# VectorE's two folds of a finished batch placed around the next batch's first maximum

**Trace summary.** How to read it: one execution, slowest core, us unless ns; L and a number is a source line. 1 busy time by engine, 2 the same in 40 slices (tenths; PEclk the granted TensorE clock), 3 DMA queues, 4 the chain that set the end, 5 groups by cost and what they waited for, 6 DMA issues and landing times.

```text
span 733.2 us, 16069 instructions
## 1 busy us (share of the span) xinstructions
PE 624.2 (85%) x4419; PEld 431.9 (59%) x4419; DVE 604.8 (82%) x713; ACT 561.8 (77%) x1194; POOL 401.7 (55%) x561
## 2 busy tenths in 40 slices
PE   4888888889888798987988878887989879888984
PEld 3556665666665566665666656555666656665663
DVE  3898799887999779997899959997799969999674
ACT  4887788876888778887988858887788879888540
POOL 3488678446555446653555664554466634556511
PEclk9698899887999979999999989999899999999655
DMA  7522200000000000000000000000000000000000
GB/s 218 189 98 75 80 22 23 10 14 23 24 23 24 17 7 22 21 22 23 15 21 8 22 23 21 22 22 16 7 22 21 22 23 18 8 0 4 4 4 7
DMA packets 20104, 22.80 MB, mean 31 GB/s; under 512 B 3412, under 2 KB 11732, under 8 KB 20052
## 3 DMA queue, kind: packets, MB, share of 16 engines
q1 hardware_dynamic: 20052, 22.26, 10.0%
HBM read 20.15 MB, written 2.10 MB: 30 GB/s over the span
## 4 chain that ended last, share of the span: by engine, by line
PE 46%; issue 20%; ACT 18%; DVE 10%; ACTq 1%; POOL 0%; DVEq 0%; POOLq 0%
PE ps_main L407 14%; PE ps_a L376 9%; PE ps_hot L363 7%; ACT hot L503 7%; DVE acc L650 6%; PE ps_b L432 4%; DVE best L662 3%; ACT tableT L509 3%; ACT parts L537 3%; PE ps_b L428 2%; PE ps_b L429 2%; PE ps_a L357 2%; PE ps_b L350 2%; PE ps_b L388 1%; ACT y_sq L555 1%
## 5 line engine op out<-in xcount | busy, mean ns | idle before, releaser
L650 DVE TENSOR_TENSOR acc<-ps_main,acc 128x1024 f32<-128x1024 f32 x384 | 468.2, 1219 | 102.9 <-PE ps_main L407 74.4
L503 ACT ACTIVATE hot<-ps_hot,hot_bias 128x512 fp32r<-128x512 f32 x416 | 285.5, 699 | 12.1 <-PE ps_hot L363 11.8
L407 PE MATMUL ps_main<-hot,tableT 64*128 64x256 f32 x1664 | 222.4, 348 | 22.0 <-DVE acc L650 20.6
L407 PEld LDWEIGHTS ps_main<-hot,tableT 64*128 64x128 f32 x1664 | 133.4, 198 | 113.0 <-issue 59.1
L509 ACT ACTIVATE tableT<-ps_a 128x512 fp32r<-128x512 f32 (+1 forms) x224 | 127.1, 567 | 92.9 <-PE ps_a L376 88.8
L363 PE MATMUL ps_hot<-mask,sign 128*128 128x256 bf16 x832 | 173.2, 293 | 6.3 <-ACT hot L503 4.2
L806 POOL TENSOR_TENSOR parts<-table,parts 128x832 fp32r<-128x832 f32 x64 | 133.8, 2105 | 35.8 <-ACT parts L537 35.8
L824 POOL TENSOR_TENSOR result<-y_out,rstd 128x128 f32<-128x128 f32 x32 | 13.2, 413 | 240.5 <-DVE rstd L667 240.5
L376 PE MATMUL ps_a<-ident_r,parts 128*128 128x128 f32 x832 | 117.3, 264 | 27.3 <-ACT tableT L509 22.0
L376 PEld LDWEIGHTS ps_a<-ident_r,parts 128*128 128x128 f32 x832 | 86.2, 144 | 76.1 <-ACT tableT L509 42.1
L640 DVE TENSOR_TENSOR table<-table,ps_b 128x52 f32<-128x52 f32 (+2 forms) x192 | 82.5, 431 | 15.3 <-PE ps_b L350 15.0
(11 more groups left out here) (85 smaller groups left out, 651.5 us busy)
## 6 DMA issues: line engine op xcount, KB each, us to landing
adj_in<-in_adj_dram SPq DMA_DIRECT2D x32, 256.0 KB, 2.6
adj_all<-in_adj_dram SPq DMA_DIRECT2D x8, 1024.0 KB, 5.5
x_in<-in_x_dram SPq DMA_DIRECT2D x32, 64.0 KB, 1.8
out_dram<-result SPq DMA_DIRECT2D x32, 64.0 KB, 1.6
sign_f<-in_sign_dram SPq DMA_DIRECT2D x1, 832.0 KB, 4.9
w_ms<-in_L_gnn_W_post_dram SPq DMA_DIRECT2D x2, 48.0 KB
w_mx<-in_L_gnn_W_post_dram SPq DMA_DIRECT2D x2, 48.0 KB
w_fold<-in_L_gnn_W_post_dram SPq DMA_DIRECT2D x2, 48.0 KB
```

The source lines that it names most:

```text
L407: last = pe.matmul(ps_main[(c + f) % 2][:, j, r % 2, :], tableT[c % 2][rows, r, :], hot[c % 2][rows, r, :], start=True, stop=True)
L503: nc.scalar.activation(hot[c % 2][:, 2 * f:2 * f + 2, :], ps_hot[(c + f) % 2][:], ACT.Relu, bias=hot_bias[:, 0:1]).then_inc(s_hot, 1)
L650: nc.vector.tensor_tensor(a, ps_main[(c + r) % 2][:], a, ALU.max).then_inc(s_acc, 1)
```

**Timings so far.**

- time, median of 3: 726.03 us (724.6 to 728.56)
- span of the profiled execution: 733.2 us
- TensorE matmul busy: 624.2 us (85%)
- VectorE busy: 604.8 us (82%)
- ScalarE busy: 561.8 us (77%)
- GpSimd busy: 401.7 us (55%)
- idle time of VectorE before its maxima (L650): 102.9 us, of it 74.4 for the look-ups (L407)
- chain that ended last: PE 46%, issue 20%, ACT 18%, DVE 10%

**Computes.**

```
h_mod = concat(x_i, x_j) @ W_pre + b_pre          # for every pair of nodes
deg   = adj.sum(-1)
mean  = einsum('bnm,bnmd->bnd', adj, h_mod) / max(deg, 1)
std   = sqrt(relu(einsum(adj, h_mod * h_mod) / max(deg, 1) - mean * mean) + EPS)
mx    = max over neighbours m of h_mod            # adj > 0
mn    = min over neighbours m of h_mod
m     = concat(mean, mx, mn, std)
m_all = concat(m, m * log(deg + 1) / 4.86, m * 4.86 / log(deg + 1))
out   = layernorm(x + concat(x, m_all) @ W_post + b_post)
```

**Patch.** In VectorE's stream of a step, the first fold instruction of batch s-3 moves from behind the first maximum of batch s-2 (r = 1) to ahead of it (r = 0), and the second fold moves from behind the second maximum (r = 2) to behind the first (r = 1). Nothing else changes: semaphores, buffers and the other engines' streams are the same.

```diff
                     if "P" in has and r in TAB_SLOTS:
                         table_step(p, c, TAB_SLOTS.index(r))
-                    if "Z" in has and r in (1, 2):
-                        fold(n, c - 3, r - 1)
+                    if "Z" in has and r in (0, 1):
+                        fold(n, c - 3, r)
                     if "Z" in has and r == FILLS - 1:
                         norm_inverse(n, c - 3)
```

**Estimate beforehand.** No engine alone was taken to bound the kernel: TensorE, ScalarE and VectorE hand over in a ring. Removing TensorE's 0.71 us wait in about 23 ordinary steps saves 16 us, from 726 to 710 us, between 702 and 720 us.

**Outcome.** Run time went down by 4.0%.

The changed kernel takes 696.11 us (695.66 to 698.96), against 725.32 us of the kernel before in the same comparison: a ratio of 0.9595, 95% interval 0.9553 to 0.9637, 29.2 us less. The forecast was 710 us, between 702 and 720 us: the direction was right; the gain that was forecast, 16 us, was a little over half of the one measured.

What follows compares the result with a forecast made beforehand.

Steps and rivals of the forecast that it cites:

- this wait: TensorE's last z product waits for `best`: 0.71 us idle in the step shown, 20.5 us over the run in 25 places.
- Its sum: Over the run: TensorE's 0.71 us saved in about 23 ordinary steps is 16 us, below the wait's 20.5 us.
- the first fold takes 1.37 us, and the first maximum starts at most 0.8 us late: VectorE, ordinary step: the 1.37 us fold starts in the 0.53 us gap, delaying the first maximum at most 0.8 us.
- `best` ends before TensorE asks for it: Ordinary step: `best` ends near 406.4 instead of 407.84, before TensorE asks, so TensorE's 0.71 us go.
- nothing is gained where a pass of the loop begins: Once in four steps, TensorE and ScalarE about 4 us late: products don't wait for `best`, no gain, fold hidden.
- The danger named: Look-ups pass on the 0.8 us delay in 23 steps, wait for `best` off the path: 744 us; slower, chance 0.04.

**Why the gain was right in its cause and nearly twice the forecast in size.**

The measured cause is TensorE's wait for `best`, the folded maxima that its last z product multiplies. Before, that product stood still for the second fold, and everything behind it in TensorE's order was late; the wait was 28.6 us at the weight loads, in 27 places, and after the change it is 2.1 us. Those 26.5 us are of the size of the 29.2 us gained (26 to 32 us by the interval). A kernel in which TensorE reads the maxima of the batch before instead, and so waits 0.2 us in all for the folds, took 696.0 us with no fold moved: the same as the changed kernel, 696.1 us. (It leaves out that the maxima are those of the right batch.)

- **The forecast named this wait and sized it wrong; this is the step that failed.** Its sum took the 0.71 us that the matmul idled in one ordinary step, times 23 steps, 16 us, less even than the 20.5 us that the matmuls' own row gives over the run. But `best` is the operand that is loaded as weights, and the weight load, which runs ahead of the matmul, had waited 1.01 us in that step. Measured from one of ScalarE's `start_acc` copies to the next, an ordinary step took 20.13 us before and 19.15 us after, so it was worth 0.98 us.
- **The steps at the head and at the tail had no term of their own in the sum.** In the five written-out steps at the head that have a fold, and in the first step of the loop, the weight load waited 1.75, 1.77, 0.64, 0.64, 0.36 and 1.83 us, 7.0 us in all. In the three long ones GpSimd's second subtraction came late (in the first of them from 57.28 to 59.24), the first fold began just behind its start (57.45) and took 2.34 us, and the second maximum and `best` followed later still. The 18 ordinary steps of the loop gave 18 us, and two steps at the tail 1.6 us. A sum over the wait's own row would have held them all; the product of one step and a count of steps did not.
- **That the first fold takes 1.37 us, and the first maximum starts at most 0.8 us late, was too careful.** In its new place the fold takes 0.69 us, since GpSimd's subtractions haven't begun; from the last maximum of one batch to the first of the next it is 1.85 us after and 1.82 us before. But this isn't where the gain came from: with the first fold alone moved up the kernel took 719.7 us, and an ordinary step still 20.0 to 20.1 us.
- **That `best` ends before TensorE asks for it was right in outcome and wrong in reasoning, so this part was luck.** The forecast moved the second fold's end by as much as its start. The runs showed that the end follows GpSimd, which subtracts parts of a table twice in a step, for 2 us each time. Before, `best` ended 6.42 us behind the start of the batch's last maximum, 0.3 us behind GpSimd's second subtraction; with both folds moved right behind the first maximum it started 1 us earlier and still ended at 6.42 us, and that kernel was slower, 749.7 us. TensorE asks at 5.45 us (387.30 against a maximum at 381.85). With the first fold alone moved up, `best` ended at 6.31 us, again 0.3 us behind the second subtraction. Only with both parts of the change does the second fold meet the first subtraction and slip in between the two, at 4.40 us: the first fold must be out of the way, and the second must not stand behind the second maximum.
- **That nothing is gained where a pass of the loop begins was right as to this wait,** save in the first pass. In the first step of the five others the last product had no wait for `best` before, and has none after; the first maximum still waited 3.04 us for ScalarE in the step shown (4.31 us before).
- **The danger named, that a late maximum holds the look-ups behind it (744 us),** didn't come in the changed kernel. It is real, though: with both folds behind the first maximum, the second maximum came late and the look-up waited 0.84 us.

What makes a fold long is shown as well: it stands still until the GpSimd subtraction in progress ends. In the profile before, all 25 first folds that began inside a subtraction, 0.1 to 1.2 us behind its start, ended 0.55 us behind its end. Of the second folds that began inside one, 22 of 23 before and all 25 after ended 0.28 or 0.29 us behind its end, though they had begun 0.1 to 1.9 us behind its start. With GpSimd's two 2 us subtractions cut into four pieces each, and both folds behind the first maximum, the second fold's median fell from 2057 to 699 ns. A slowing by shares of bandwidth would have left it long. GpSimd stands still in its turn: a piece that began 0.1 us behind the start of a first fold took 1.05 us in place of 0.60, and the fold 0.69 us. The Trainium skill says the same, in "SBUF — State Buffer", section "Who interferes with whom": a VectorE instruction with two SBUF inputs contends with a GpSimd instruction that reads SBUF, and the one that comes second is blocked until the other ends. The traces agree: in the kernels before and after, the folds, with both inputs in SBUF, last 0.68 to 2.35 us and 0.41 to 2.10 us for the same work, and the maxima, with one input in PSUM, 1.21 to 1.23 us throughout, beside GpSimd or not.

The clock is no rival for the main cause. It was granted at 0.946 in the profile after and 0.916 in that before, which bears on the spans. But at a like clock the difference stays: the executions of the kernel before that were granted 0.935 to 0.946 took 723.7 to 730.7 us, and the four of the changed kernel, granted 0.938 to 0.946, took 695.7 to 699.0 us.

What stays open: the 2.7 us between the wait that went (26.5 us) and the gain (29.2 us) were not traced; they lie within the interval of the gain. Nor was it separated why the kernels with the cut subtractions, 721.4 and 721.8 us, stay 25 us behind the changed one, though TensorE waited only 8.0 and 2.1 us for `best` in them.

**What to carry to other kernels.**

Size a wait by the row that sums it over the run, and where the awaited tile is a matmul's weights, by the weight load's row. An instruction whose duration varies two- to fivefold for one shape, as the folds' here, may be waiting inside its own record: look for what runs beside it on the other engine, and whether its end keeps one distance from that engine's, since it then follows that engine and not its place in the order. Before moving such an instruction, find the moment at which its consumer asks, and the gap between the other engine's instructions that lies ahead of that moment.

**What was not expected of the hardware.**

- A two-input maximum of VectorE on SBUF, 128x256, took 414 ns alone, and up to 2098 ns where it began 0.14 us behind the start of a GpSimd subtraction of 2 us. VectorE's records count that standstill as busy.
- It holds the other way too: GpSimd's `result` took 0.40 us before and 0.75 us where the first fold had begun 0.2 us ahead of it.
- Cutting each GpSimd subtraction of 128x832 into four cost a quarter more GpSimd time, its own standstills included (133.8 to 166.2 us over the run with the old order of the folds). In that kernel TensorE's wait for `best` fell by 20.6 us and the time by only 6 us.
